# The high and low part of the normalised activations, moved from VectorE to ScalarE and GpSimd

## The chip, the cores and the metric

The kernel runs on the 8 cores of one Trainium2 chip. Two cores work on one sequence of the batch of four: each computes the first feed-forward and the keys of the whole sequence of 1024 tokens, and then about half of the queries, 640 tokens, through attention and the second feed-forward. The metric is the time of one execution on the device, in microseconds (us), of the slowest core. The cores exchange nothing. The engines of a core are TensorE (PE; its weight loads are PEld), VectorE (DVE), ScalarE (ACT), GpSimd (POOL) and SyncE (SP, which issues DMAs). Each runs its own list of instructions in order, and they wait for one another by semaphores.

## What is computed

Three residual branches, each after a normalisation: half a feed-forward block, attention with binarised weights, and the same feed-forward block again. The change is in the feed-forward block, which has two layers and runs twice:

```python
def _layer(x, wqkv, qs, ksc, wo, lg, lb, w1, b1, w2, b2):
    h = shift_token(x)
    q, k, v = split(h @ wqkv)
    q = l2norm(q) * qs
    k = l2norm(k) * ksc
    q, k = rotary_xpos(q, k)
    o = local_attention(q, k, v)          # 8 heads, windows of 64, one window back
    x = x + o @ wo
    h = shift_token(x)
    mu, var = h.mean(-1), h.var(-1)
    h = (h - mu) / jnp.sqrt(var + 1e-05) * lg + lb      # the second normalisation
    h = h @ w1 + b1
    a, g = jnp.split(h, 2, axis=-1)
    h = a * jax.nn.gelu(g, approximate=False)
    return x + h @ w2 + b2
...
x = x + 0.5 * ffn(layernorm(x))
x = x + attention(layernorm(x))
x = x + 0.5 * ffn(layernorm(x))
```

The products with w1 are made of three products each: activations and weights are split in a high part (rounded to the format fp32r) and a low part (what is left), and high times high, high times low weight and low times high are added up.

## The kernel before

`ffn_phase` runs one feed-forward block. It is called twice: as f0 for 8 tiles of 128 tokens and as f1 for 5 tiles. Activations lie with the 128 channels on the partitions and tokens along the free dimension. Work is laid out in steps. In step `s` the tile `x` is projected and rotated, the tile before it (`n`) gets its scores, and the one before that (`d`) its softmax and its output. Behind them come groups of two tiles (256 columns; the first group of each layer of f1 has one tile, 128 columns): in the step where `plan.group(step, 0)` gives a group `first`, its attention output is added, its channels are centred, squared, averaged, and scaled; in the next step, as `second`, it goes through w1, gelu, gate and w2. There are 4 groups in each of 2 layers of f0, and 3 in each of f1: 14 groups in all.

Nothing plans the order: each engine's block loops over the steps and calls the same small functions in an order written by hand, and that order is what the engine executes. What the change touches:

- VectorE, `scale_centred` (L1139, L1141): waits for the reciprocal deviation (`rstd_ready`, from ScalarE's `deviation`, L1005 and L1007), multiplies the centred values in PSUM by it, once into `hn_high` (rounded, `hn_split`) and once into `hn` (`hn_ready`). `rest_of_normed` (L1145) subtracts the two into `hn_low` (`hn_staged`). Then VectorE goes on with `add_probs` (L1114, L1119) of the next step, which waits for ScalarE's exponentials (L973), `rotate` (L1081, L1088), which waits for ScalarE's squares (L939), and `gate` (L1151), which waits for the products with w1 and for ScalarE's `gelu` (L1013).
- ScalarE in such a step: ..., `deviation`, `exponentials` (L973), `evict_outputs` (L987, writes oT), and in the next step `squares` (L939), `evict_qk` (L968), the load of the table for gelu, `gelu` (L1013).
- GpSimd: `divide` (L670), `rest` (L660), `add` (L678) and `normalise` (L688) of the newest tile; nothing of the groups. In steps without a new tile VectorE does the division (L670 too).
- TensorE, `gated` (L843, L844, L846): the first of three chunks waits for `hn_ready`, makes the two products with `hn_high`, waits for `hn_staged` and makes the one with `hn_low`. It follows the transposes of queries and keys (`turn_qk`, L755) in TensorE's order. The second chunk often uses the same PSUM bank as the first, and waits for its gate.

The normalisations of the fourteen groups start on VectorE (first row of L1139) at 84.4, 106.8, 129.8, 152.5, 174.7, 197.2, 217.8 and 233.1 us in f0, and at 481.9, 503.8, 524.9, 547.8, 567.5 and 582.9 in f1. At 233.1 and 582.9 a group is alone: no tile is left beside it. In f0, ScalarE and VectorE also do the first normalisation of the attention branch in such late steps (L172 to L185).

## Time and profile before

| | us |
|---|---|
| median of 3 runs | 591.79 (590.46 to 592.6) |
| the profiled execution | 595.91 |
| its span on the slowest core (core 5) | 594.1 |
| spans of the 8 cores | 582.2 to 594.1 |
| VectorE busy | 402.6 (68%) |
| ScalarE busy | 348.4 (59%) |
| GpSimd busy | 188.2 (32%) |
| TensorE busy | 455.8 (77%) |

The first feed-forward fills the span from about 33 to 240 us, the attention branch the middle, and the second feed-forward the time from about 441 us to the end. Times in the rows are microseconds from the start of the span; a row gives the start, the duration, the engine, the line, the operation, what is written and read, and in brackets how long the engine had been idle before it and what released it. A duration can overlap the next instruction's, as the engines are pipelined. "Busy" counts these durations, not whether anybody waited for them.

### The profile page before, as it was taken

The numbers are of one execution on the slowest core, as the hardware profiler recorded it, in microseconds if no ns is written. First come the engines' busy times: TensorE is split into PE (matmuls) and PEld (weight loads), VectorE is DVE, ScalarE is ACT, GpSimd is POOL, SyncE is SP. The second block draws the span as 40 slices with busy tenths as digits, with TensorE's granted clock in tenths as the row PEclk, the third lists the DMA queues.
The fourth block names the chain that finished last, engine by engine and source line by source line (L and its number), as shares of the span: only waits on it lengthen the run. The fifth ranks groups of instructions, "written<-read, shape, count | busy, mean of one in ns | idle before, by whom it ended". The sixth has DMA issues, their size and how long they took to land. (4 is left out here: it accounts for less than half of the span.)

```text
span 594.1 us, 10971 instructions; the slowest of 8 cores (582.2 to 594.1 us)
## 1 busy us (share of the span) xinstructions
PE 455.8 (77%) x4280; PEld 288.7 (49%) x4280; DVE 402.6 (68%) x610; ACT 348.4 (59%) x570; POOL 188.2 (32%) x137
## 2 busy tenths in 40 slices
PE   5057899999999887525039999999966898888875
PEld 2045677777777665301013333433233676666654
DVE  3066888988888874758029989886027688768852
ACT  3035586877887867400016676676834477676763
POOL 9004885666665700420000000000002655145400
PEclk9658899999999999858559999999979799998996
DMA  7244001001001000121110000000001010010000
GB/s 184 13 114 122 19 21 36 10 20 35 22 19 29 19 1 2 55 85 81 79 45 1 2 2 1 1 0 2 1 2 36 19 29 19 12 26 19 11 5 19
DMA packets 13737, 18.08 MB, mean 30 GB/s; under 512 B 3868, under 2 KB 9158, under 8 KB 13470
## 3 DMA queue, kind: packets, MB, share of 16 engines
q1 hardware_dynamic: 13350, 17.33, 10.5%
q0 software_dynamic: 336, 0.04, 0.6%
q8 instruction: 35, 0.57, 0.4%
q14 instruction: 16, 0.13, 0.1%
HBM read 9.41 MB, written 1.61 MB: 19 GB/s over the span
## 5 line engine op out<-in xcount | busy, mean ns | idle before, releaser
L1645 ACT ACTIVATE att_probs<-psum 128x512 f32<-128x512 f32 (+1 forms) x128 | 83.2, 702 | 91.0 <-PE psum L1597 90.8
L1663 DVE TENSOR_REDUCE att_neg_half<-psum 128x1 f32<-128x512 f32 x160 | 102.5, 685 | 43.7 <-PE psum L1579 42.7
L660 POOL TENSOR_TENSOR f_h_low<-xs,f_h_high 64x256 fp32r<-64x256 f32 x16 | 11.3, 703 | 228.1 <-ACT f_h_high L933 227.6
L1597 PE MATMUL psum<-Q,K 128*128 128x256 bf16 (+1 forms) x256 | 47.4, 305 | 28.8 <-DMA Q<-att_m_rows 28.2
L678 POOL TENSOR_TENSOR f_rot<-f_rot 128x1024 f32<-128x1024 f32 x24 | 57.0, 2375 | 35.9 <-DVE f_rot L1088 35.3
L1579 PE MATMUL psum<-K,Q 128*128 128x512 bf16 x160 | 56.2, 410 | 15.6 <-DMA Q<-q_parts 13.7
L707 PE MATMUL psum<-wqkv_high,f_h_high 128*128 128x512 f32 x72 | 36.8, 510 | 30.6 <-DVE f_h_low L660 23.1
L688 POOL TENSOR_TENSOR f_rot<-f_rot,f_rnorm 128x512 f32<-128x512 f32 x48 | 51.6, 1095 | 24.0 <-ACT f_rnorm L961 21.7
L670 POOL TENSOR_TENSOR f_rot<-f_rot,f_inverse 128x1024 f32<-128x1024 f32 x21 | 39.8, 1896 | 43.2 <-DVE f_inverse L1119 43.2
L1597 PEld LDWEIGHTS psum<-Q,K 128*128 128x128 bf16 x256 | 22.6, 99 | 53.0 <-issue 30.6
L1607 PE MATMUL psum<-att_probs,vq 128*9 128x256 f32 (+1 forms) x512 | 46.9, 438 | 0.5 <-ACT att_probs L1645 0.5
L1114 DVE TENSOR_REDUCE f_total<-f_rot 128x8 f32<-128x1024 f32 x26 | 31.6, 1216 | 10.8 <-ACT f_rot L973 10.8
L1579 PEld LDWEIGHTS psum<-K,Q 128*128 128x128 bf16 x160 | 15.9, 100 | 47.3 <-DVE att_neg_half L1663 25.5
L1081 DVE TENSOR_TENSOR f_rot<-psum,tab 128x1024 f32<-128x1024 f32 x26 | 31.3, 1203 | 11.1 <-ACT f_sq L939 11.0
L755 PE MATMUL psum<-ident,f_rot 128*128 128x128 f32 x208 | 32.5, 294 | 7.7 <-POOL f_rot L688 6.2
L979 ACT ACTIVATE f_probsT<-psum 128x1024 f32<-128x1024 f32 x26 | 26.6, 1023 | 18.3 <-PE psum L784 18.3
L968 ACT ACTIVATE f_qkT<-psum 128x1024 f32<-128x1024 f32 x26 | 26.7, 1028 | 14.0 <-PE psum L755 14.0
L707 PEld LDWEIGHTS psum<-wqkv_high,f_h_high 128*128 128x128 f32 x72 | 15.3, 213 | 37.6 <-DVE f_h_low L660 24.5
L843 PE MATMUL psum<-f_hn_high,w_high 128*114 128x256 f32 (+1 forms) x84 | 26.4, 314 | 9.2 <-DVE f_u L1151 3.8
L1088 DVE TENSOR_TENSOR f_rot<-psum,tab 128x512 f32<-128x512 f32 x52 | 33.2, 680 | 0.0
L1103 DVE TENSOR_REDUCE f_neg_max<-psum 128x8 f32<-128x1024 f32 x26 | 31.6, 1216 | 1.8 <-PE psum L777 1.5
L1151 DVE SCALAR_TENSOR_TENSOR f_u<-psum,b_all,f_u 114x256 f32<-114x256 f32 (+1 forms) x42 | 19.3, 463 | 19.5 <-ACT f_u L1013 17.7
(175 smaller groups left out, 1146.6 us busy)
## 6 DMA issues: line engine op xcount, KB each, us to landing
f_v_mix<-f_v_cur SPq DMA_DIRECT2D x48, 128.0 KB, 2.3
K<-k_parts SPq DMA_DIRECT2D x3, 576.0 KB
late_base<-in_rot SPq DMA_DIRECT2D x1, 1024.0 KB, 11.0
su_wqkv<-in_L_ffn_wqkv SPq DMA_DIRECT2D x1, 768.0 KB, 7.9
late_wqkv<-in_L_ffn_wqkv SPq DMA_DIRECT2D x1, 768.0 KB, 6.5
k_parts<-prj_parts_k SPq DMA_DIRECT2D x3, 256.0 KB, 2.0
late_w<-in_L_ffn_w SPq DMA_DIRECT2D x2, 341.0 KB
Q<-q_parts SPq DMA_DIRECT2D x1, 648.0 KB
```

The costliest lines, as they stand in the source:

```text
L670: ops.tensor_tensor(probs, probs, inverse[:, n.s % 2, :].unsqueeze(2).broadcast_to([P, FH, P]), ALU.mult).then_inc(p_ready, 1)
L678: ops.tensor_tensor(rot[n.s % 4][:, :], rot[n.s % 4][:, :], rot2[n.s % 2][:, :], ALU.add).then_inc(add_done, 1)
L688: ops.tensor_tensor(qk, qk, rnorm[:, n.s % 2, i * FH:(i + 1) * FH].unsqueeze(2).broadcast_to([P, FH, FD]), ALU.mult).then_inc(done, 1)
L707: nc.tensor.matmul(out, high, w_high, start=True, stop=False)
L755: last = nc.tensor.transpose(pair(n)[:, i // 4, (i % 4) * P:(i % 4 + 1) * P], rot[n.s % 4][:, i * P:(i + 1) * P], m.ident[:, :])
L1088: last = nc.vector.tensor_tensor(dst[:, :, :, 32 * i:32 * i + 32], qk[:, :, :, 32 - 32 * i:64 - 32 * i], two[:, :, :, 32 * i:32 * i + 32], ...
L1103: nc.vector.tensor_reduce(most, scores, AX.X, ALU.max, negate=True).then_inc(max_ready, 1)
L1579: last = nc.tensor.matmul(bank[:, :], Q[qc][:, head(j, h), at], K[:, head(j, h), kc * 512:(kc + 1) * 512], start=True, stop=True)
L1597: last = nc.tensor.matmul(e_slot(e)[:, h % 2, 0:columns(qc)], K[:, head(j, h), kt * P:(kt + 1) * P], Q[qc][:, head(j, h), :], start=True, ...
L1607: last = nc.tensor.matmul(O[32 * h:32 * h + DH + 1, 0:columns(qc)], vq[:, kt, head(j, h), :], probs[:, g % 2, h, 0:columns(qc)], start=kt ...
L1645: nc.scalar.activation(probs[:, g % 2, 2 * e:2 * e + 2, 0:columns(qc)], e_slot(e)[:, :, 0:columns(qc)], ACT.Exp, scale=float(DH) ** -0.5). ...
L1663: last = nc.vector.tensor_reduce(neg_half[:, j, row, kc:kc + 1], bank[:, :], AX.X, ALU.max, negate=True)
```

## The change

The high part is no longer made by VectorE's multiplication. VectorE makes `hn` alone. ScalarE copies it into `hn_high`, which rounds it, in a new function `split_normed` that stands between the exponentials and the eviction of the outputs. GpSimd subtracts, in `rest_of_normed`, which stands after the normalisation of the newest tile. TensorE's first chunk waits for `hn_split`, which ScalarE now raises, in place of `hn_ready`.

```diff
             def gated(f, k):
                 if k == 0:
                     pe.wait_ge(m.w1_split, f.layer + 1)
-                    pe.wait_ge(hn_ready, f.n + 1)
+                    pe.wait_ge(hn_split, f.n + 1)
...
+            def split_normed(f):
+                act.wait_ge(hn_ready, f.n + 1)
+                if f.n >= 1:
+                    act.wait_ge(g_ready, f.n * CH)
+                nc.scalar.activation(hn_high[:, 0:f.width], hn[:, 0:f.width], ACT.Copy).then_inc(hn_split, 1)
...
                 if n and not (step == 1 and late_weights):
                     exponentials(n)
+                if first:
+                    split_normed(first)
                 if d and not (second and not late):
                     evict_outputs(d)
...
             def scale_centred(f):
                 dve.wait_ge(rstd_ready, f.n + 1)
-                if f.n >= 1:
-                    dve.wait_ge(g_ready, f.n * CH)
-                nc.vector.tensor_tensor(hn_high[:, 0:f.width], g_half(f), hn[:, 0:f.width], ALU.mult).then_inc(hn_split, 1)
-                dve.wait_ge(hn_split, f.n + 1)
                 nc.vector.tensor_tensor(hn[:, 0:f.width], g_half(f), hn[:, 0:f.width], ALU.mult).then_inc(hn_ready, 1)
-
-            def rest_of_normed(f):
-                dve.wait_ge(hn_ready, f.n + 1)
-                nc.vector.tensor_tensor(hn_low[:, 0:f.width], hn[:, 0:f.width], hn_high[:, 0:f.width].bitcast(FP32),
-                                        ALU.subtract).then_inc(hn_staged, 1)
...
                 if first:
                     scale_centred(first)
-                    rest_of_normed(first)
...
+            def rest_of_normed(f):
+                pool.wait_ge(hn_split, f.n + 1)
+                if f.n >= 1:
+                    pool.wait_ge(g_ready, f.n * CH)
+                nc.gpsimd.tensor_tensor(hn_low[:, 0:f.width], hn[:, 0:f.width], hn_high[:, 0:f.width].bitcast(FP32),
+                                        ALU.subtract).then_inc(hn_staged, 1)
+
             for step in steps:
                 x, before, d = plan.tile(step), plan.tile(step - 1), plan.tile(step - 2)
-                early = plan.staged(step, False)
+                first, early = plan.group(step, 0), plan.staged(step, False)
...
                     normalise(pool, nc.gpsimd, x)
+                if first:
+                    rest_of_normed(first)
```

In the order of VectorE, at the group whose normalisation starts at 106.8 us: tab is a table of the rotation that is made here, total the sum of the probabilities, u the gelu and then the gated values. Before:

```order
L225 TENSOR_TENSOR tab<-late_base,late_scales 128x1024
L1139 TENSOR_TENSOR f_hn_high<-psum,f_hn 128x256
L1141 TENSOR_TENSOR f_hn<-psum,f_hn 128x256
L1145 TENSOR_TENSOR f_hn_low<-f_hn,f_hn_high 128x256
L1114 TENSOR_REDUCE f_total<-f_rot 128x8
L1119 RECIPROCAL f_inverse<-f_total 128x8
L1081 TENSOR_TENSOR f_rot<-psum,tab 128x1024
L1088 TENSOR_TENSOR f_rot<-psum,tab 128x16x32 x2
L1151 SCALAR_TENSOR_TENSOR f_u<-psum,b_all,f_u 114x256
```

and with the change, where the lines have other numbers:

```order
L225 TENSOR_TENSOR tab<-late_base,late_scales 128x1024
L1145 TENSOR_TENSOR f_hn<-psum,f_hn 128x256
L1122 TENSOR_REDUCE f_total<-f_rot 128x8
L1127 RECIPROCAL f_inverse<-f_total 128x8
L1089 TENSOR_TENSOR f_rot<-psum,tab 128x1024
L1096 TENSOR_TENSOR f_rot<-psum,tab 128x16x32 x2
L1150 SCALAR_TENSOR_TENSOR f_u<-psum,b_all,f_u 114x256
```

Two of three instructions between the table and the sum are gone.

In the order of ScalarE at the same group: rot holds the probabilities, oT the attention outputs, sq the squares of the new tile, qkT the turned queries and keys. Before:

```order
L1005 ACTIVATE f_hn<-psum,eps 128x256
L1007 ACTIVATE f_hn<-f_hn 128x256
L973 ACTIVATE f_rot<-f_rot 128x1024
L987 ACTIVATE f_oT<-psum 128x4x128
L939 ACTIVATE f_sq<-psum 128x1024
L968 ACTIVATE f_qkT<-psum 128x1024
L1013 ACT_TABLE_LOAD
L1013 ACTIVATE f_u<-psum,b_all 114x256
```

and with the change:

```order
L1005 ACTIVATE f_hn<-psum,eps 128x256
L1007 ACTIVATE f_hn<-f_hn 128x256
L973 ACTIVATE f_rot<-f_rot 128x1024
L1013 ACTIVATE f_hn_high<-f_hn 128x256
L987 ACTIVATE f_oT<-psum 128x4x128
L939 ACTIVATE f_sq<-psum 128x1024
L968 ACTIVATE f_qkT<-psum 128x1024
L1019 ACT_TABLE_LOAD
L1019 ACTIVATE f_u<-psum,b_all 114x256
```

The copy into hn_high stands ahead of oT, and with it ahead of the squares, qkT, the table load and the first gelu.

In the order of GpSimd, at the same group (the second of the phase), the difference is one row, between the normalisation of the newest tile and the next division:

```order
 L678 TENSOR_TENSOR f_rot<-f_rot 128x1024
 L688 TENSOR_TENSOR f_rot<-f_rot,f_rnorm 128x512 x2
+L1232 TENSOR_TENSOR f_hn_low<-f_hn,f_hn_high 128x256
 L670 TENSOR_TENSOR f_rot<-f_rot,f_inverse 128x1024
 L660 TENSOR_TENSOR f_h_low<-xs,f_h_high 64x256 x2
```

The subtraction now stands there, and the division of the next step waits in the queue behind it.

## Rows read from the trace of the kernel before

**Rows 1.** The page: busy time, share of the span, instructions.

```profile
PE 455.8 (77%) x4280; PEld 288.7 (49%) x4280; DVE 402.6 (68%) x610; ACT 348.4 (59%) x570; POOL 188.2 (32%) x137
```

**Rows 2.** Instructions of the tile f_hn: duration ns min/median/max, first and last start, forms.

```profile
L1007 ACT ACTIVATE f_hn<-f_hn x14: 309/417/417, 83.4 to 582.4; 128x256 f32<-128x256 f32 x12, 128x128 f32<-128x128 f32 x2
...
L1145 DVE TENSOR_TENSOR f_hn_low<-f_hn,f_hn_high x14: 358/425/623, 85.3 to 583.8; 128x256 fp32r<-128x256 f32 x12, 128x128 fp32r<-128x128 f32 x2
```

**Rows 3.** Groups of GpSimd by shape: count | busy us, mean ns | idle before.

```profile
L660 POOL TENSOR_TENSOR f_h_low<-xs,f_h_high 64x256 fp32r<-64x256 f32 x16 | 11.3, 703 | 228.1 <-ACT f_h_high L933 227.6
...
L273 POOL TENSOR_TENSOR wqkv_low<-late_wqkv,wqkv_high 128x512 fp32r<-128x512 f32 x3 | 4.1, 1373 | 0.0
```

**Rows 4.** Timeline of 105.8 to 112.6, group at 106.8: start, duration, instruction, [idle].

```profile
105.85 0.42 ACT L1007 ACTIVATE f_hn<-f_hn 128x256 f32<-128x256 f32 x1
106.18 1.04 ACT L973 ACTIVATE f_rot<-f_rot 128x1024 f32<-128x1024 f32 x1
106.85 0.41 DVE L1139 TENSOR_TENSOR f_hn_high<-psum,f_hn 128x256 fp32r<-128x256 f32 x1
...
107.13 0.60 ACT L987 ACTIVATE f_oT<-psum 128x512 f32<-128x512 f32 x1
...
108.09 1.21 DVE L1114 TENSOR_REDUCE f_total<-f_rot 128x8 f32<-128x1024 f32 x1
...
110.56 1.28 DVE L1088 TENSOR_TENSOR f_rot<-psum,tab 128x512 f32<-128x512 f32 x2
...
110.91 0.47 ACT L1013 ACTIVATE f_u<-psum,b_all 114x256 f32<-114x256 f32 x1
...
111.75 0.47 DVE L1151 SCALAR_TENSOR_TENSOR f_u<-psum,b_all,f_u 114x256 f32<-114x256 f32 x1
...
112.28 0.37 PE L843 MATMUL psum<-f_hn_high,w_high 128*114 128x256 f32 x1 [0.72 <-DVE f_u L1151]
```

**Rows 5.** Timeline of 174.5 to 180, the group at 174.7.

```profile
175.56 0.60 ACT L987 ACTIVATE f_oT<-psum 128x512 f32<-128x512 f32 x1
...
179.31 0.47 ACT L1013 ACTIVATE f_u<-psum,b_all 114x256 f32<-114x256 f32 x1
...
179.88 0.48 DVE L1151 SCALAR_TENSOR_TENSOR f_u<-psum,b_all,f_u 114x256 f32<-114x256 f32 x1
```

**Rows 6.** Timeline of 486.5 to 487.2, first gate of the group at 481.9.

```profile
486.91 0.35 DVE L1151 SCALAR_TENSOR_TENSOR f_u<-psum,b_all,f_u 114x128 f32<-114x128 f32 x1 [0.25 <-ACT f_u L1013]
```

**Rows 7.** Timeline of 153 to 154, group at 152.5: eviction of oT.

```profile
153.40 0.60 ACT L987 ACTIVATE f_oT<-psum 128x512 f32<-128x512 f32 x1 [0.93 <-PE psum L803]
```

**Rows 8.** Timeline of 217.6 to 222, the group at 217.8.

```profile
217.67 1.04 ACT L973 ACTIVATE f_rot<-f_rot 128x1024 f32<-128x1024 f32 x1
...
219.05 1.21 DVE L1114 TENSOR_REDUCE f_total<-f_rot 128x8 f32<-128x1024 f32 x1
...
221.81 0.44 PE L784 MATMUL psum<-ident,f_rot 128*128 128x128 f32 x2 [0.74 <-DVE f_rot L670]
```

**Rows 9.** Timeline of 567 to 572, the group at 567.5.

```profile
567.34 1.04 ACT L973 ACTIVATE f_rot<-f_rot 128x1024 f32<-128x1024 f32 x1
...
568.93 1.21 DVE L1114 TENSOR_REDUCE f_total<-f_rot 128x8 f32<-128x1024 f32 x1
```

**Rows 10.** Timeline of 233 to 235.2, the last group of f0.

```profile
233.11 0.42 DVE L1139 TENSOR_TENSOR f_hn_high<-psum,f_hn 128x256 fp32r<-128x256 f32 x1 [3.79 <-ACT f_hn L1007]
...
233.47 0.42 ACT L180 ACTIVATE ln_rstd<-ln_log_var 128x256 f32<-128x256 f32 x1
...
234.14 0.35 PE L843 MATMUL psum<-f_hn_high,w_high 128*114 128x256 f32 x1 [1.59 <-DVE f_hn L1141]
...
234.50 0.37 PE L846 MATMUL psum<-f_hn_low,w_high 128*114 128x256 f32 x1
```

**Rows 11.** Busy by windows: stretch, length, PE, PEld, DVE, ACT, POOL, PEclk, DMA, GB/s.

```profile
234.00:237.00 3.00, 2.86 (x20) 2.47 (x20) 1.69 (x4) 2.46 (x4) 0.00 (x0) 1.00 0.00 0
583.80:588.10 4.30, 4.20 (x19) 4.24 (x20) 1.71 (x4) 1.30 (x4) 0.00 (x0) 0.50 0.12 34
```

## The prediction

> **What bounds the kernel now.** I read the page's busy shares first, then the operations on the tile f_hn, then the timeline around each of the fourteen places where they stand. No engine is full: TensorE 77%, VectorE 68%, ScalarE 59%, GpSimd 32% [rows 1]. The share of GpSimd invites the change; whether VectorE's time is worth anything is for the timeline to say. A group of tokens is normalised in one step ("first") and gated in the next ("second"). The chain that sets the pace of the steady steps runs through both: x1 is added, VectorE works without a pause through rotation, sums, maximum, shift, normalisation, sum of probabilities and next rotation up to the first gate (L1151); TensorE waits for that gate before the second gated product (idle 0.72) [rows 4]; then gelu, gate, gelu, gate alternate between the engines. So the start of the first gate is what to follow. It has two releasers: VectorE itself, and the first gelu of ScalarE, which ends at 110.91 + 0.47 = 111.38, only 0.37 before the gate starts at 111.75 [rows 4]. ScalarE runs without a pause from the exponential at 106.18 to that gelu (oT, squares, qkT, table load, gelu). In the group at 174.7 that slack is already 0.10 (179.31 + 0.47 against 179.88) [rows 5], and in that at 481.9 the gate waits for the gelu (idle 0.25) [rows 6].
>
> **The change, part by part.**
>
> Removed from VectorE: the high product and the low subtraction, 0.42 us each in a group of 256 columns [rows 2, 4], so some 0.84 per group, 14 groups: 11.4 us of work, two of the groups being half as wide. What comes behind them, the sum of probabilities (L1114), needs the exponential. At 106.18 + 1.04 = 107.22 that is done, so L1114 could start at 107.3 instead of 108.09, 0.8 earlier [rows 4]. Of this no more than 0.37 - 0.03 = 0.34 can reach the gate, even were ScalarE not touched.
>
> Added to ScalarE: one Copy of 128x256, SBUF to SBUF. Its nearest row is the Exp of the same shape, L1007, 0.42 (0.31 in half width) [rows 2]; the instruction behind that one started 0.33 after it (105.85 to 106.18) [rows 4]. So 0.33 to 0.42, lower value taken where the engine runs on, and nothing below 0.33, as no row of that size is below. It stands between the exponential and the eviction of oT. In the group at 106.8 hn is there at 106.85 + 0.41 + 0.04 = 107.30; ScalarE would have gone on at 107.13 [rows 4], so it waits 0.17 and then copies: oT, and all that is queued behind it on ScalarE (squares, qkT, table load, gelu), comes 0.50 to 0.59 later. The gelu then ends at 111.88 to 111.97 and the gate starts at 111.91 to 112.00, against 111.75: **0.2 lost** where the removed work promised a gain. Three groups have this form, since VectorE does weight or table work ahead of the normalisation (84.4, 106.8, 129.8): 3 x 0.2 = 0.6. The later qkT also holds back the scores on TensorE by 0.55, which its idle time of 0.72 before the second gated product covers [rows 4].
>
> Where VectorE waits for the deviation instead, hn is ready before the exponential ends, and the copy costs its 0.33 alone; the slack to the gate is 0.10 - 0.03: 0.3 lost at 174.7 [rows 5]. I take 0.3 and 0.2 for the two wide groups of this form (174.7, 197.2; the second has rotation and sums in the other order) and 0.25 for the two half-wide ones (481.9, where no slack is left [rows 6], and 547.8): 1.0.
>
> Where oT waits for TensorE anyway the copy is free, and the gate is held by the gelu, so the saving is idle too. At 153.40 oT had been waited for 0.93 [rows 7], and the copy would be over by 152.49 + 0.42 + 0.04 + 0.42 = 153.4. Three groups (152.5, 503.8, 524.9) at nothing. That cover is gone on a core whose TensorE comes earlier; then each costs 0.3.
>
> Two groups have no new tile beside them (217.8, 567.5). There VectorE also divides the probabilities, and TensorE waits for that (idle 0.74) [rows 8]. The exponential ends at 217.67 + 1.04 = 218.71, so L1114 starts at 218.74, not 219.05: 0.3 gained. In the other it ends at 567.34 + 1.04 = 568.38 against a start at 568.93; 0.5 gained [rows 9]. Together **0.8 gained**. The gated products of those steps get their operands later, but have until the transposed probabilities to catch up.
>
> Moved to GpSimd: the subtraction. The nearest row is L660, the same subtraction of 64 partitions x 256 columns, 0.70; a subtraction of 512 columns took 1.37 [rows 3], half of which is 0.69. I take 0.70, with 0.6 to 1.0 as bounds. GpSimd waits in its queue for hn_split; behind it stands the next division, which waits for VectorE's inverse in any case. In steady steps TensorE has the transposes and two high products ahead of the low one; that hides it. In the two last groups (233.1, 582.9) nothing does. At 233.1: hn is there at 233.53, but ScalarE still runs L180 from 233.47 and the copy starts at 233.84, ends at 234.26; 0.07 to GpSimd, 0.70, 0.07 to TensorE gives 235.1 for the low product which was at 234.50: **0.6 lost** [rows 10]. At 582.9 no L180 stands in the way, and TensorE runs its products at 0.50 of its clock, 1.2 GHz (4.20 us for 19) [rows 11], so it reaches the low one later by itself: 0.2 lost. Together 0.8.
>
> The weight against this move, from the Trainium skill (GPSIMD Engine Reference, 8. Key points): for elementwise work VectorE is about twice as fast. By it the subtraction would cost 2 x 0.42 = 0.85, an estimate from that page, and the two last groups 0.15 more each, which makes the sum 0.3 larger. The row of L660 is what I go by.
>
> TensorE waits for hn_split where it waited for hn_ready: the first by the copy, the second by VectorE's second product. In the steady steps both lie before the transposes end. Free.
>
> **Sum**: 0.6 + 1.0 + 0 - 0.8 + 0.8 = 1.6 us longer. The profiled execution took 595.91 (span 594.1 with 1.8 around it) and would take 597.5; the median of the three runs is 591.79, 4.1 below it, so 593.4 is the forecast, 0.27% above. Its bounds: copy at 0.33 or 0.42 (0.1 in each of seven groups), subtraction 0.6 or 1.0, cover at the three free groups kept or lost (0.9): 592.2 to 594.9. A measurement of this kernel tells about 0.3%, that is 1.8 us, from no change.
>
> **The rivals.**
>
> VectorE is the bound after all. That is the case if ScalarE's delay is not passed on to the gate, from less than 0.34 on. If the copy found a pause, the three groups would gain 0.34 each, the four nothing, and with -0.8 and +0.8 the sum is 1.0 shorter: 590.8, still within 0.3%. Were the gelu not late either, the three would gain 0.8 each and the four 0.3, which makes 2.4 + 1.2 + 0.8 - 0.8 = 3.6 shorter: 588.2, **faster**. For it speaks VectorE's unbroken work before the gate; against it the 0.37 and 0.10 of slack, and the idle 0.25.
>
> The full delay is carried, **slower**. If the slack at the gate is used up by something else, the three groups lose 0.55 and the four 0.35, 1.65 + 1.4 in place of 1.6: with the tails 593.4 + 1.45 = 594.8. It decides from where scores, not the gate, hold the second gated product, that is from a delay above 0.72; the trace leaves 0.17 to that.
>
> The clock of the last products of the first feed-forward. They run at the full clock, 2.4 GHz, after an idle time of 1.59 [rows 10], while those of the second feed-forward ran at half. 20 operations at full clock took 2.86 us, which is 2.6 for 18, against 19 in 4.20 at half, 4.0 for 18 [rows 11]. An idle time longer by 0.3 to 0.6 could tip them: 1.4 more, 594.8, slower. The Trainium skill (TensorE: Matmul & The Clock Gate, Part 1) says that the reduced clock is the default and activity releases it; the rows at both levels agree, but not on which side of it this idle time falls.
>
> Nothing is seen: ScalarE and GpSimd hide what they take, and VectorE's saving is idle time: the 590.8 to 591.8 of the first rival's mild form.
>
> **Chances.** Forecast 0.50, of which 0.36 falls within 0.3% (below 593.6) and 0.14 above it. Copy hidden, 590.8 to 591.8: 0.14. VectorE the bound, 588.2: 0.06. Full delay, 594.8: 0.18. Clock or a dearer subtraction, 594.8: 0.12. So faster 0.06, same 0.50, slower 0.44. The range of 590.6 to 595.4 leaves out the fast rival and the far ends of the slow ones.
>
> **What would show it.** In the profile after, VectorE should have some 11 us less work and longer idle before L1150, ended by the gelu; the sum of probabilities should start with the end of the exponential. ScalarE should show fourteen copies of 0.42 or 0.31, and oT 0.5 later after the exponential in the first three groups, 0.33 in the next. GpSimd's subtraction should take 0.7. The two groups with the division should be shorter by 0.3 and 0.5, the last products start 0.3 later in the first feed-forward and hold at the first low one. I am wrong if the interval from one normalisation to the next in the steady steps does not grow by 0.2 to 0.3, or if the idle time before the gate stays VectorE's own.

## The result, and the profile after

Seven runs of the changed kernel have a median of 593.82 us (593.18 to 594.93), seven of the kernel before 591.28 (589.26 to 592.6). The medians differ by 2.5 us; the ratio of the runs is 1.0035, with a 95% interval of 1.0018 to 1.0052, which makes 2.1 us (1.1 to 3.1) for the change. Forecast were 593.4 and 0.27% on 591.79, range 590.6 to 595.4. Medians are of all runs, while a ratio, which is not their quotient, leaves out executions in which the cores of one die ran longer at a lower clock. The profiled execution took 594.62, its span is 592.8. The one of before took 595.91, but up to its first normalisation it had spent 4.6 us more on that core (ScalarE's first rounding, ahead of all that the change touches, starts at 31.7 there and at 27.2 after), so the two spans are not compared; distances from one normalisation to the next are.

The page of the kernel after, busy time of each engine and the group of the gate:

```profile
PE 460.3 (78%) x4280; PEld 290.2 (49%) x4280; DVE 390.3 (66%) x582; ACT 352.9 (60%) x584; POOL 197.5 (33%) x151
...
L1150 DVE SCALAR_TENSOR_TENSOR f_u<-psum,b_all,f_u 114x256 f32<-114x256 f32 (+1 forms) x42 | 19.4, 464 | 24.9 <-ACT f_u L1019 24.9
```

Against [rows 1], VectorE has lost 12.3 us of work, ScalarE has 4.5 more and GpSimd 9.3 more. The gate is L1150 now, the gelu L1019. All 24.9 us of idle time ahead of the gate end with the gelu, as the prediction wanted to see; before the change it was 19.5 us, 17.7 of them ended by the gelu.

The operations on the tile f_hn after (duration ns min/median/max, first and last start), for [rows 2]:

```profile
L1145 DVE TENSOR_TENSOR f_hn<-psum,f_hn x14: 291/424/426, 79.8 to 581.3; 128x256 f32<-128x256 f32 x12, 128x128 f32<-128x128 f32 x2
...
L1013 ACT ACTIVATE f_hn_high<-f_hn x14: 294/401/418, 80.3 to 581.7; 128x256 fp32r<-128x256 f32 x12, 128x128 fp32r<-128x128 f32 x2
...
L1232 POOL TENSOR_TENSOR f_hn_low<-f_hn,f_hn_high x14: 457/728/740, 80.8 to 582.2; 128x256 fp32r<-128x256 f32 x12, 128x128 fp32r<-128x128 f32 x2
```

In the wide groups the copy takes 0.40 to 0.42, the subtraction 0.73 on GpSimd. The timeline of the steady group that answers to [rows 4] (start, duration, instruction, [idle]); it stands 4.43 us earlier here:

```profile
101.42 0.42 ACT L1007 ACTIVATE f_hn<-f_hn 128x256 f32<-128x256 f32 x1
...
101.75 1.04 ACT L973 ACTIVATE f_rot<-f_rot 128x1024 f32<-128x1024 f32 x1
...
102.82 1.22 DVE L1122 TENSOR_REDUCE f_total<-f_rot 128x8 f32<-128x1024 f32 x1
102.86 0.42 ACT L1013 ACTIVATE f_hn_high<-f_hn 128x256 fp32r<-128x256 f32 x1
103.18 0.58 ACT L987 ACTIVATE f_oT<-psum 128x512 f32<-128x512 f32 x1
103.36 0.73 POOL L1232 TENSOR_TENSOR f_hn_low<-f_hn,f_hn_high 128x256 fp32r<-128x256 f32 x1
...
106.91 0.47 ACT L1019 ACTIVATE f_u<-psum,b_all 114x256 f32<-114x256 f32 x1
...
107.48 0.48 DVE L1150 SCALAR_TENSOR_TENSOR f_u<-psum,b_all,f_u 114x256 f32<-114x256 f32 x1 [0.35 <-ACT f_u L1019]
...
108.02 0.37 PE L843 MATMUL psum<-f_hn_high,w_high 128*114 128x256 f32 x1 [0.59 <-DVE f_u L1150]
```

Read it from the start of L1007. The sum of probabilities begins 1.40 later, right behind the exponential, where it began 2.24 later [rows 4]: VectorE does gain its 0.84. The eviction of oT is at 1.76 against 1.28, 0.48 late, since the copy stands ahead of it. The gelu inherits 0.43 of that (5.49 against 5.06), and the gate starts at 6.06 against 5.90: 0.16 late, with 0.35 of idle VectorE ahead of it. What the change gave VectorE goes into this wait and into the one for ScalarE's squares ahead of the rotation (0.43 of idle time ahead of L1089, none before the change).

The last group of the first feed-forward after, for [rows 10], and its products, for [rows 11]:

```profile
230.44 0.40 ACT L1013 ACTIVATE f_hn_high<-f_hn 128x256 fp32r<-128x256 f32 x1
...
230.91 0.73 POOL L1232 TENSOR_TENSOR f_hn_low<-f_hn,f_hn_high 128x256 fp32r<-128x256 f32 x1 [14.56 <-ACT f_hn_high L1013]
...
230.98 0.34 PE L843 MATMUL psum<-f_hn_high,w_high 128*114 128x256 f32 x1 [1.79 <-ACT f_hn_high L1013]
...
231.69 0.37 PE L846 MATMUL psum<-f_hn_low,w_high 128*114 128x256 f32 x1 [0.25 <-POOL f_hn_low L1232]
```

The same kernel by windows (length, then busy us of PE, PEld, DVE, ACT, POOL, the granted clock, DMA share, GB/s):

```profile
231.60:235.20 3.60, 3.51 (x17) 3.51 (x18) 0.97 (x2) 1.48 (x3) 0.04 (x1) 0.56 0.00 0
```

TensorE waits 1.79 instead of 1.59, then 0.25 once more for the low part, and behind that its granted clock is 0.56 of full speed in this stretch where [rows 11] had 1.00: nearly all at 1.2 GHz. From the end of L1007 to the output xs this group takes 7.85 us on this core against 5.94 before.

### The profile page after: what moved, and what is told of

Its sections match the earlier page's. It is cut to its first block and busy times, and to the rows that moved or that the text cites. A ratio compares the mean times of both kernels' runs of the same rounds, so it can differ in the third digit from the quotient of the medians.

```text
span 592.8 us, 10983 instructions; the slowest of 8 cores (587.4 to 592.8 us)
## 1 busy us (share of the span) xinstructions
PE 460.3 (78%) x4280; PEld 290.2 (49%) x4280; DVE 390.3 (66%) x582; ACT 352.9 (60%) x584; POOL 197.5 (33%) x151
## 5 line engine op out<-in xcount | busy, mean ns | idle before, releaser
L660 POOL TENSOR_TENSOR f_h_low<-xs,f_h_high 64x256 fp32r<-64x256 f32 x16 | 11.2, 701 | 228.2 <-ACT f_h_high L933 227.7
L1586 PE MATMUL psum<-K,Q 128*128 128x512 bf16 x160 | 58.3, 424 | 14.8 <-DMA Q<-q_parts 14.8
L707 PE MATMUL psum<-wqkv_high,f_h_high 128*128 128x512 f32 x72 | 36.5, 506 | 26.3 <-DVE f_h_low L660 18.7
L1122 DVE TENSOR_REDUCE f_total<-f_rot 128x8 f32<-128x1024 f32 x26 | 31.7, 1217 | 14.2 <-ACT f_rot L973 14.2
L1089 DVE TENSOR_TENSOR f_rot<-psum,tab 128x1024 f32<-128x1024 f32 x26 | 31.5, 1212 | 13.9 <-ACT f_sq L939 13.7
L1150 DVE SCALAR_TENSOR_TENSOR f_u<-psum,b_all,f_u 114x256 f32<-114x256 f32 (+1 forms) x42 | 19.4, 464 | 24.9 <-ACT f_u L1019 24.9
L1111 DVE TENSOR_REDUCE f_neg_max<-psum 128x8 f32<-128x1024 f32 x26 | 31.7, 1218 | 1.8 <-PE psum L777 1.5
L939 ACT ACTIVATE f_sq<-psum 128x1024 f32<-128x1024 f32 x26 | 26.4, 1017 | 9.6 <-PE psum L709 7.0
## 6 DMA issues: line engine op xcount, KB each, us to landing
late_base<-in_rot SPq DMA_DIRECT2D x1, 1024.0 KB, 12.3
```

The costliest lines, as they stand in the source:

```text
L707: nc.tensor.matmul(out, high, w_high, start=True, stop=False)
L1111: nc.vector.tensor_reduce(most, scores, AX.X, ALU.max, negate=True).then_inc(max_ready, 1)
L1586: last = nc.tensor.matmul(bank[:, :], Q[qc][:, head(j, h), at], K[:, head(j, h), kc * 512:(kc + 1) * 512], start=True, stop=True)
```

## Distances

For every kernel I measured, on each of the eight cores, the time from the end of L1007 in one group to its end in the next. For the last group of each feed-forward the distance runs to its output xs (first) or to the end of the span (second). Below is the difference to the kernel before, taken core by core, and of the eight differences the median; one profiled execution each, in us. Columns 84.4 to 217.8 and 481.9 to 567.5 are the groups by their start in the profile before. "Steady" is the sum of the columns of the groups with a new tile beside them: 84.4 to 197.2 in the first feed-forward, 481.9 to 547.8 in the second.

| | 84.4 | 106.8 | 129.8 | 152.5 | 174.7 | 197.2 | 481.9 to 547.8 | steady | 217.8 | 567.5 | last, first | last, second | sum | measured |
|---|---|---|---|---|---|---|---|---|---|---|---|---|---|---|
| forecast | .2 | .2 | .2 | 0 | .3 | .2 | .5 | 1.6 | -.3 | -.5 | .6 | .2 | 1.6 | |
| after | .20 | .30 | .29 | 0 | .28 | .07 | .26 | 1.40 | .10 | -.62 | 1.82 | .30 | 3.0 | +2.1 |
| e1 | .18 | .30 | .30 | 0 | .28 | .07 | .38 | 1.51 | .10 | -.01 | .08 | -.02 | 1.7 | +0.7 |
| e2 | -.24 | -.13 | -.38 | 0 | 0 | -.22 | .08 | -.89 | -.02 | -.50 | .95 | .31 | -0.2 | -0.2 |
| e3 | .18 | .30 | .30 | 0 | .28 | .08 | .62 | 1.76 | .12 | -.72 | -.01 | .16 | 1.3 | +0.8 |
| e4 | .18 | .30 | .30 | 0 | .28 | .07 | .41 | 1.54 | .32 | -.66 | 1.69 | .30 | 3.2 | +3.0 |
| e5 | .18 | .30 | .30 | 0 | .29 | .07 | .41 | 1.55 | -.32 | -.72 | 1.67 | .30 | 2.5 | |
| e7 | .18 | .30 | .29 | 0 | .28 | .08 | .39 | 1.52 | .10 | -.65 | .54 | -1.07 | 0.4 | |
| e8 | -.25 | -.13 | -.38 | 0 | .01 | -.21 | .35 | -.61 | -.02 | -.47 | 0 | 0 | -1.1 | -0.9 |
| e11 | -.24 | -.13 | -.37 | .01 | 0 | -.21 | .36 | -.58 | -.32 | -.52 | -.01 | -1.19 | -2.6 | -4.6 |
| e12 | .01 | 0 | 0 | 0 | 0 | 0 | .11 | .12 | -.01 | -.17 | -.01 | -1.27 | -1.3 | -1.1 |

"Sum" adds steady, the two groups with a division and the two last. "Measured" is the ratio of the timed runs applied to the kernel before; its interval is about 1 us to either side, 1.5 for e11 and 1.7 for e12. The two columns agree within that but for e11. Two distances scatter among kernels that do the same there: that from the group at 524.9 from -0.07 to 0.28 (the change, e1, e3, e4, e5, e7), and that at 567.5 from -0.17 to 0.09 where nothing is changed (e6, e9, e10, e12). So sums are good to some 0.4. A last group also depends on chance: whether TensorE runs it at 2.4 or at 1.2 GHz differs between the cores of one execution. Counting the cores at 1.2 GHz in the last group of the first feed-forward: 3 of 8 before, 7 of 8 after.

## The experiments

**e1: the copy alone.** Kernel before, and a copy on ScalarE where the change puts one.

```diff
+            def copy_only(f):
+                act.wait_ge(hn_split, f.n + 1)
+                nc.scalar.activation(spare[:, 0:f.width], hn_high[:, 0:f.width].bitcast(FP32), ACT.Copy)
...
                     exponentials(n)
+                if first:
+                    copy_only(first)
                 if d and not (second and not late):
                     evict_outputs(d)
```

> The kernel before, with one more instruction per group: ScalarE copies hn_high into a spare tile at the place of the new copy, after the same wait. Nothing is taken from VectorE, nothing goes to GpSimd, nobody reads the spare tile. Theory (ScalarE's place ahead of oT sets the loss of the steady steps): the distances from one normalisation to the next grow as in the changed kernel, 0.2, 0.3, 0.3, 0, 0.3, 0.1 us in the first feed-forward, and the step at 567.5 shows no gain of 0.5; the sum is 1.2 in the first feed-forward up to its last group, 0.3 to 0.4 for that group by the later table load, and 0.5 to 1.0 in the second: 2 to 3 us over the kernel before. Rival (the loss comes from GpSimd's late low part or from the new waits of TensorE): the distances stay within 0.05 of the kernel before, and the time within 1 us of it.

Measured: 593.01 (ten runs) against 592.01, ratio 1.0011, interval 0.9993 to 1.0029. The distances say more than the time: those of the steady steps are those of the change to 0.02 up to the group at 217.8. Its ScalarE and the gate in the same group, core 5:

```profile
100.58 1.04 ACT L974 ACTIVATE f_rot<-f_rot 128x1024 f32<-128x1024 f32 x1
101.69 0.42 ACT L1012 ACTIVATE f_spare<-f_hn_high 128x256 fp32r<-128x256 f32 x1
102.01 0.58 ACT L988 ACTIVATE f_oT<-psum 128x512 f32<-128x512 f32 x1
...
106.31 0.48 DVE L1158 SCALAR_TENSOR_TENSOR f_u<-psum,b_all,f_u 114x256 f32<-114x256 f32 x1
```

oT begins 1.43 after the exponential, as after the change (103.18 - 101.75), and the gate 5.73 after it, again as after the change (107.48 - 101.75). So VectorE with 0.84 more work per group is no later at the gate. ScalarE's queue alone sets the loss of the steady steps; what was taken from VectorE is worth nothing there. Of the time I had expected more, 2 to 3 us: the later table load was to cost 0.3 to 0.4 in the last group of the first feed-forward and the second feed-forward 0.5 to 1.0, and they show 0.08 and some 0.4.

**e2: the subtraction alone.** VectorE keeps both products, GpSimd subtracts, ScalarE is as before.

```diff
-                    rest_of_normed(first)
...
+            def rest_of_normed(f):
+                pool.wait_ge(hn_ready, f.n + 1)
+                if f.n >= 1:
+                    pool.wait_ge(g_ready, f.n * CH)
+                nc.gpsimd.tensor_tensor(hn_low[:, 0:f.width], hn[:, 0:f.width], hn_high[:, 0:f.width].bitcast(FP32),
+                                        ALU.subtract).then_inc(hn_staged, 1)
```

> The kernel before, with the subtraction alone moved to GpSimd; VectorE still makes the high part and hn, ScalarE has no copy. Theory: with ScalarE left alone, VectorE's 0.42 does reach the first gate, up to the slack of 0.34 against the gelu: the distances shrink by 0.3 in the three groups with table work ahead (0.4 where the slack allows), by 0.1 at 174.7 and 0.0 to 0.1 at 481.9 and 547.8; the groups with the division gain 0.3 and 0.4, of which the one of the first feed-forward may be lost to another wait; the two last groups lose 0.3 each. Sum 0.5 to 1.5 us less than before, 3 less than the changed kernel. Rival (GpSimd's low part holds TensorE in steady steps too): distances grow by 0.1 to 0.3 as in the changed kernel and the time is at or above the kernel before.

Measured: 592.52 (ten runs), ratio 0.9997, interval 0.9978 to 1.0015. The same group on core 5:

```profile
100.30 1.04 ACT L973 ACTIVATE f_rot<-f_rot 128x1024 f32<-128x1024 f32 x1
101.24 0.59 ACT L987 ACTIVATE f_oT<-psum 128x512 f32<-128x512 f32 x1
...
101.91 0.73 POOL L1228 TENSOR_TENSOR f_hn_low<-f_hn,f_hn_high 128x256 fp32r<-128x256 f32 x1
...
105.60 0.48 DVE L1146 SCALAR_TENSOR_TENSOR f_u<-psum,b_all,f_u 114x256 f32<-114x256 f32 x1
```

The gate is 5.30 after the exponential, where it was 5.57 before. With ScalarE left alone the relief of VectorE counts, and 0.89 are gained over the steady steps, 0.50 at 567.5. At 217.8 only 0.02 are gained, although the sum of probabilities starts 0.3 earlier there too, and ScalarE has no copy. The last groups take the gain back: the low part is there 0.35 later than VectorE's was, and 6 of 8 cores run the first feed-forward's last products at half clock (more on these six below). I had expected a sum of 0.5 to 1.5 less than before. So the two halves of the change have opposite signs in the steady steps: GpSimd's half pays there and costs latency at the end, ScalarE's costs in the steady steps.

**e3: the change but for the last groups.** Groups with no tile beside them (`not plan.tile(f.end - 1) and not plan.tile(f.end - 2)`) take VectorE's three operations as before; shown are VectorE's lines and ScalarE's.

```diff
+                if first and alone(first):
+                    rest_of_normed(first)
...
-                if first:
+                if first and not alone(first):
                     split_normed(first)
```

> The changed kernel, with the last group of each feed-forward (the one with no tile beside it) on the old path, all on VectorE. Theory: what those two groups cost is the longer way over ScalarE and GpSimd, 0.6 and 0.2 by their latency, and where a core's TensorE falls to half its clock through the longer idle time, some 1.2 to 1.4 more; the last group of the first feed-forward, from its deviation to its output, is back at the kernel before on every core whose clock there is that of before. The time falls by 0.8 to 2 us against the changed kernel. Rival (the half clock there has to do with how the cores lie in time, not with the idle time added): the latency part of 0.6 comes back, the clock's 1.2 stays on most cores.

Measured: 592.73 (ten runs), ratio 1.0013, interval 0.9997 to 1.0029. The first feed-forward's last group is at 5.94 to 5.95 on all eight cores. The rest of the change stays as it was. So with the short path back the half clock of the changed kernel is gone, too. By the times, the last groups hold 1.3 of the change's 2.1 us (each of the two figures is good to about 1 us); by the distances, 2.0.

**e4: the variance of the attention branch later.** The group at 217.8 did not gain its 0.3. The timeline after, for [rows 8]:

```profile
215.27 1.22 DVE L1122 TENSOR_REDUCE f_total<-f_rot 128x8 f32<-128x1024 f32 x1 [0.52 <-ACT f_rot L973]
...
218.04 1.09 PE L784 MATMUL psum<-ident,f_rot 128*128 128x128 f32 x8 [0.20 <-DVE f_rot L670]
218.40 0.88 DVE L1150 SCALAR_TENSOR_TENSOR f_u<-psum,b_all,f_u 114x256 f32<-114x256 f32 x2 [0.42 <-ACT f_u L1019]
...
219.53 0.41 DVE L372 COPY att_w<-psum 128x256 f32<-128x256 f32 x1
...
220.00 1.12 PE L165 MATMUL psum<-ln_sq,mean_ones 128*128 128x512 f32 x2 [0.16 <-DVE att_w L372]
...
221.05 0.34 PE L803 MATMUL psum<-f_probsT,f_v_mix 128*64 128x64 f32 x4
```

The exponential starts at 214.20. The transposes L784 come 3.84 later, against 4.14 in [rows 8]: the 0.3 was there. But L165 begins 5.80 later, and in the kernel before, where this row stands, 5.78 later:

```profile
223.45 1.03 PE L165 MATMUL psum<-ln_sq,mean_ones 128*128 128x512 f32 x2
```

L165, the variance for the attention branch that stands in TensorE's queue ahead of the outputs L803, waits for VectorE's copy L372; that stands behind two gates, and those wait for the gelu. This wait does not need ScalarE's copy: in e2 L165 starts 0.1 earlier and the gain is 0.02. The copy makes the gelu and the gates later, which adds the 0.10 that e1, too, loses there. The theory of e4 was that moving L165 behind the outputs frees them.

```diff
-                if early_norm:
-                    early_norm.tensor_variance(pe, step)
                 if d:
                     outputs(d, step)
+                if early_norm:
+                    early_norm.tensor_variance(pe, step)
```

> The changed kernel, with one thing moved on TensorE: in the step of the last but one group of the first feed-forward the variance matmul of the attention branch's normalisation (L165) goes behind the outputs of the newest probabilities. Theory (that matmul waits for VectorE's copy of the weights, which waits in its queue for the gates, which wait for the later gelus; it is what ate the 0.3 that the earlier division brought): the distance from the normalisation at 217.8 to the next falls from 0.1 above before to 0.3 below it, 0.4 or more less than in the changed kernel; the whole time by about as much. Rival (the 0.3 is lost elsewhere on that way, in the eviction or in the clock): no change in that distance.

Measured: 594.61 (ten runs), ratio 1.005, interval 1.003 to 1.0071. The distance grew by 0.32 in place of falling. TensorE in e4:

```profile
220.07 0.34 PE L803 MATMUL psum<-f_probsT,f_v_mix 128*64 128x64 f32 x4 [0.57 <-issue]
...
221.16 1.12 PE L165 MATMUL psum<-ln_sq,mean_ones 128*128 128x512 f32 x2
...
222.12 1.46 PE L853 MATMUL psum<-f_u,w 114*128 114x256 f32 x6
```

The outputs do come early now, but L165 no longer fills time in which TensorE waited for ScalarE's transposed probabilities; its 1.1 us stands ahead of the products with w2 (L853) instead. That cure was wrong, and it left the cause untested.

**e5: the weight copy ahead of the gates.** The other way to release L165: both copies of the weights, L370 and L372, go ahead of the first gate in VectorE's queue, else the change as it is. (Their old place, behind the second gate, is not printed.)

```diff
+                if early_norm:
+                    early_norm.keep_weights(dve, step)
                 if second:
                     gate(second, 0)
```

> The changed kernel, with VectorE's two copies of the turned attention weights (L370, L372) ahead of the first two gates of that step instead of behind them. Theory (in the group at 217.8 the 0.3 gained by the earlier division is lost because L165 on TensorE waits for those copies, they for the gates, and the gates for gelus that ScalarE's copy has made later): L165 starts right behind the gated products, and the distance from the normalisation at 217.8 to the next falls from 0.1 above the kernel before to 0.1 or 0.2 below it. Rival (the 0.3 goes elsewhere, for example because L165 only fills an idle time that ends with the eviction of the probabilities): the distance stays 0.1 above. Nothing else changes.

```profile
219.19 1.09 PE L784 MATMUL psum<-ident,f_rot 128*128 128x128 f32 x8 [0.21 <-DVE f_rot L670]
219.39 0.41 DVE L372 COPY att_w<-psum 128x256 f32<-128x256 f32 x1
219.72 0.86 DVE L1150 SCALAR_TENSOR_TENSOR f_u<-psum,b_all,f_u 114x256 f32<-114x256 f32 x2
...
220.82 1.02 PE L165 MATMUL psum<-ln_sq,mean_ones 128*128 128x512 f32 x2
...
221.77 0.34 PE L803 MATMUL psum<-f_probsT,f_v_mix 128*64 128x64 f32 x4
```

L165 starts 1.63 after L784 and waits for nobody, where it was 1.96 after the change. The distance is 0.32 below that of the kernel before, so the gain of 0.3 exists and was taken by the wait for L372. e11 below shows the same without ScalarE's copy: -0.32 at 217.8, where e8, which differs there only by the place of the two copies, has -0.02. (One run, 595.93; of the time of one run nothing is concluded.)

**e6, e9, e10: what tips the clock.** Kernel before, in the last groups only: e6 one more product on VectorE ahead of its own, e9 one more between hn and the low subtraction, e10 two more ahead. Their results are read by nobody. e9 copies the wait of e2, without GpSimd in it. The first piece is that of e6 (e10 has it twice, the second time into hn_low), the second that of e9.

```diff
+                if alone(f):
+                    nc.vector.tensor_tensor(spare[:, 0:f.width], g_half(f), hn[:, 0:f.width], ALU.mult)
...
+                if alone(f):
+                    nc.vector.tensor_tensor(spare[:, 0:f.width], hn[:, 0:f.width], hn[:, 0:f.width], ALU.mult)
```

> The kernel before, with one more product of 256 columns on VectorE ahead of the two of the last group of each feed-forward; its result goes to a spare tile that nobody reads. No work on ScalarE or GpSimd. Theory (any longer idle time of TensorE there tips its clock, whoever causes it): the last group of the first feed-forward, from its deviation to its output, takes 5.94 + 0.45 = 6.4 us where the clock stays full and 7.6 to 7.9 where it falls, and it falls on most cores, six or more of eight, against three of eight in the kernel before. Rival (the fall of the clock in the changed kernel is chance, or belongs to its other engines' work): about as many cores at half clock as before, three of eight, the rest at 6.4.

> The kernel before, with one more product of 256 columns (of hn with itself, into a spare tile) on VectorE between hn and the low part of the last group of each feed-forward. TensorE's first two gated matmuls come as before, the low one 0.35 later, with no work on GpSimd or ScalarE: the shape of the wait in the kernel with the subtraction moved, where six of eight cores fell to half clock, while a delay of the same size ahead of all gated matmuls left seven of eight at the full one. Theory (it is the wait inside the first products that tips the clock): six or more cores take 7.5 us from deviation to output in the first feed-forward, the rest 6.3. Rival (GpSimd's part in it, or chance): three of eight or fewer at half clock.

> The kernel before, with two more products of 256 columns on VectorE ahead of the two of the last group of each feed-forward (one result is overwritten, one is not read). TensorE waits some 0.8 longer there in one piece. Theory (only the length of TensorE's idle time counts, and 0.34 was too little): most cores at half clock, 8.0 us from deviation to output in the first feed-forward. Rival (a wait in one piece does not tip it): most at 6.7, full clock.

Measured (single runs of 592.4, 593.81 and 593.84), by the last group of the first feed-forward, from the end of L1007 to xs:

| kernel | wait added | cores at 1.2 GHz | us at 2.4, at 1.2 |
|---|---|---|---|
| before | none | 3 of 8 | 5.95, 7.29 to 7.38 |
| e1, e3, e8 | none | 4, 0, 3 of 8 | 5.95, 7.26 to 7.45 |
| e6 | 0.34, in one piece | 1 of 8 | 6.28, 7.42 |
| e9 | 0.34, ahead of the first low product | 6 of 8 | 6.29, 7.34 to 7.66 |
| e2 | 0.35, ahead of the first low product | 6 of 8 | 6.30, 7.50 to 7.61 |
| e10 | 0.66, in one piece | 6 of 8 | 6.60, 7.67 to 7.86 |
| after, e4, e5 | 0.57, in two pieces | 7, 8, 8 of 8 | 6.51, 7.53 to 8.01 |

Half clock costs 1.0 to 1.5 us in such a group. With no wait added it comes on 10 of 32 cores, with 0.57 or more on 29 of 32. In e10 the wait is VectorE's alone and six cores fell, so it takes neither GpSimd nor ScalarE.

The count of cores alone misleads for e2 and e9, since the traces also have the moment at which the granted clock fell. Counted from the end of L1007, the first product starts at 1.06 and the first low one is due at 1.42 where nothing is added. The ten falls without an added wait are at 0.91 to 1.41, and none follows within these products. In e2 five of the six are at 1.07 to 1.30, before its added wait could begin; its first product on core 1 runs as slowly as that of a core of the kernel before that fell:

```profile
225.75 0.52 PE L843 MATMUL psum<-f_hn_high,w_high 128*114 128x256 f32 x1 [1.59 <-DVE f_hn L1141]
```

The sixth is at 2.24. In e9 they are at 1.22, 1.27, 1.42, 1.44, 2.37 and 2.46. After the change all seven are later than 1.45, in e4, e5 and e10 7, 8 and 3, in e6 one. So later falls, which no core without an added wait had, come on 25 of 32 cores with 0.57 or more and on 4 of 24 with 0.34 or 0.35. In e6 I had counted on most cores falling and one did; that the place of a wait of this length makes a difference, these runs do not show.

**e7 and e12: TensorE kept busy in that wait.** The change (e7) and the kernel before (e12), each with four matmuls of 512 columns in the last groups ahead of the gated products, into a free bank; nobody reads them.

```diff
+                if second and alone(second):
+                    for _ in range(4):
+                        nc.tensor.matmul(m.bank[4][:, :], m.wqkv_high[:, 0, 0:P], m.wqkv_high[:, 0, 0:512], start=True, stop=True)
                 if second:
                     gated(second, 0)
```

> The changed kernel, with four more matmuls of 512 columns (a result that nobody reads, in a free bank) on TensorE just ahead of the gated products of the last group of each feed-forward, in the time in which it waits for the normalisation. Theory (the clock falls because TensorE idles there): with some 1 us of the idle time of 1.8 filled, the last group of the first feed-forward takes 6.5 us on all or nearly all cores instead of 7.7 to 7.8; that of the second, where the clock was already at half before the wait, gains less or nothing, and loses up to 0.3 if the added matmuls run at half clock into the time of the gated ones. Rival (the clock there does not answer to that wait): 7.7 to 7.8 on most cores as before.

> The kernel before, with the four matmuls that nobody reads alone. Theory (TensorE's clock in the last groups answers to what fills its wait): the last group of the first feed-forward at 5.94 on all eight cores and that of the second at 9.9 to 10.0 instead of 11.3; nothing else moves; 1.4 us less on all cores and 1.3 more on those that were at half clock: 0.2 to 0.4% in the time. Rival (the clock follows how the cores lie in time): some cores stay at 7.3.

The timeline of e7, core 5, where L890 are the four and L847 is the first product:

```profile
227.27 1.28 PE L890 MATMUL psum<-wqkv_high 128*128 128x512 f32 x4
...
229.42 0.34 PE L847 MATMUL psum<-f_hn_high,w_high 128*114 128x256 f32 x1 [0.86 <-ACT f_hn_high L1020]
```

Its windows in both last groups, core 3:

```profile
230.00:233.50 3.50, 3.23 (x22) 2.56 (x21) 1.15 (x3) 2.69 (x5) 0.50 (x1) 1.00 0.00 0
580.00:584.00 4.00, 3.66 (x22) 2.45 (x20) 1.73 (x4) 2.71 (x4) 0.00 (x0) 1.00 0.02 4
```

e7 took 589.70 (one run), e12 590.41, ratio 0.9981, interval 0.9953 to 1.0009. With 1.28 us of work in the wait the idle time ahead of L847 is 0.86, the granted clock is 1.00 and the group takes 6.48 to 6.50 on all eight cores of e7: the added latency of 0.54 is left, the clock's 1.3 are gone. That shows that 1.82 is two things. (Of the time of one run nothing is concluded.) e12 has 5.94 to 5.95 there on all eight cores, and 9.62 to 10.15 in the second feed-forward, both about as expected. I had expected little or nothing of the second feed-forward's last group in e7. It fell from some 11.3 to 10.1. There the four matmuls run at half clock, and so do the first products; here on core 3:

```profile
576.80 2.05 PE L890 MATMUL psum<-wqkv_high 128*128 128x512 f32 x4
578.73 0.53 PE L847 MATMUL psum<-f_hn_high,w_high 128*114 128x256 f32 x1
```

The clock rises among the products, and from 580 on it is 1.00; over all of them it is 0.77 to 1.00 on the eight cores of e7 and 0.71 to 0.98 on those of e12, against 0.50 to 0.52 before.

**e8 and e11: what pays, put together.** e8 moves the subtraction to GpSimd only where a tile stands beside the group (e2 with the condition of e3). e11 is e8 with e5's move of L372 and e7's four matmuls. So neither puts anything on ScalarE. Of e8 the first piece is VectorE's, the second GpSimd's.

```diff
                     scale_centred(first)
+                if first and alone(first):
+                    rest_of_normed(first)
...
+                if first and not alone(first):
+                    rest_of_normed(first)
```

> The kernel before, with the subtraction moved to GpSimd except in the last group of each feed-forward, which stays on VectorE whole. Theory: the distances are those of the kernel with the subtraction moved (0.24, 0.13, 0.38, 0, 0, 0.22, 0.02 shorter in the first feed-forward; 0.5 shorter at 567.5 in the second), and the last groups are those of the kernel before, 5.94 us at full clock: 1.0 + 0.5 = 1.5 us less than before, 0.25%. Rival (the clock takes it back somewhere else, or other engines were hiding it): within 0.5 us of the kernel before.

> The version that the runs so far point to: the kernel before, with the subtraction on GpSimd except in the last group of each feed-forward, the two copies of the attention weights ahead of the gates, and four matmuls that nobody reads ahead of the gated products of the last groups. Theory: 1.0 less in the steady steps of the first feed-forward, 0.3 less in its group with the division, 0.5 less in that of the second; the last group of the first at 5.94 on all cores, and that of the second at some 9.9 instead of 11.3: 3.2 us less than before on a core that was at full clock, 4.5 on one that was not; 0.5 to 0.8% in the time. Rival (the parts hinder each other, or the slowest core is set by something outside these steps): less than 0.3%.

Measured: e8 592.18 (ten runs) against 592.4, ratio 0.9985, interval 0.9967 to 1.0004, which can hardly be told from no change; its distances show a gain in the steady steps (0.61) and at 567.5 (0.47), and nothing lost in the last groups; 1.5 us had been expected. e11 588.24 (585.47 to 590.72, six runs) against 592.44, ratio 0.9923, interval 0.9898 to 0.9948: some 4.6 us (3.1 to 6.0) faster than the kernel before, and so better than both kernels. Its busy times:

```profile
PE 459.8 (78%) x4273; PEld 292.1 (50%) x4288; DVE 395.7 (67%) x598; ACT 348.8 (59%) x570; POOL 195.9 (33%) x149
```

The table's distances explain 2.6 of the 4.6. The median of the cores is blind to cores that ran at half clock before; the time goes by the slowest core, and if that is such a one it gains 1.3 more with the matmuls. In the profiled execution of the kernel before it was not (core 5 ran this group at 2.4 GHz), so the gap stays open.

## Why the prediction was right or wrong

**What bounds the kernel: right.** The gate waits for the gelu, not for VectorE (24.9 of 24.9 us of its idle time), and e1 and e2 take the two apart: the copy alone costs what the change costs in the steady steps. No run puts the copy in another place of ScalarE's queue, so that part of the cost is shown for this place, not for the move to ScalarE as such. The rivals in which VectorE is the bound fell: the steady steps lost 1.40.

**The steady steps: right in mechanism and sum, 1.40 against 1.6, not in each term.** Taken at 0.2, the group at 84.4 lost 0.20, but those at 106.8 and 129.8 lost 0.30 and 0.29. The gate is 0.16 late in the first of these, as worked out; the rest arises behind it. The rows of the kernel after:

```profile
107.69 0.41 ACT L933 ACTIVATE f_h_high<-xs 64x256 fp32r<-64x256 f32 x1
...
108.25 1.41 POOL L660 TENSOR_TENSOR f_h_low<-xs,f_h_high 64x256 fp32r<-64x256 f32 x2 [1.99 <-ACT f_h_high L933]
...
109.72 0.50 PE L707 MATMUL psum<-wqkv_high,f_h_high 128*128 128x512 f32 x1
```

Behind the gelu ScalarE rounds the next input (L933), GpSimd subtracts (L660) and TensorE projects it (L707), 8.30 after the start of L1007. Before, the same product was 8.02 behind the L1007 of [rows 4]:

```profile
112.25 1.42 POOL L660 TENSOR_TENSOR f_h_low<-xs,f_h_high 64x256 fp32r<-64x256 f32 x2 [0.74 <-ACT f_h_high L933]
...
113.87 0.48 PE L707 MATMUL psum<-wqkv_high,f_h_high 128*128 128x512 f32 x1
```

This chain hangs on ScalarE and is 0.42 late: its subtractions end 8.24 after the start of L1007, where it was 7.82. Before, L707 came 0.20 behind their end, in the queue behind TensorE's transposes; now it comes 0.06 behind, so that 0.14 of slack are used up and 0.28 are left. In e1 L707 is at 8.30 too. In e2, with the chain as before (7.80), it is at 7.86: there the gate's 0.27 become 0.16. The group at 84.4 has no such chain behind its gate and lost only the 0.2. The step that missed is the one that ended the count at the gate. At 174.7 the 0.3 was right (0.28), at 197.2 the 0.2 was 0.07: there the second gated product waits for VectorE's rotation (idle 1.09 before, 0.89 after), not for the gate. The second feed-forward's two were 0.16 and 0.17 against 0.25. The three groups called free cost 0, 0 and -0.07.

**The groups with a division: one right, one wrong.** At 567.5 the gain was 0.62 for 0.5 (0.62 to 0.72 in the five kernels that have the change there); its sum of probabilities starts right with the end of the exponential, as worked out. At 217.8 the step failed that read "the gated products of those steps get their operands later, but have until the transposed probabilities to catch up": it asked only who waits for the products, not what stands in VectorE's queue behind the gates. L372 does, TensorE's L165 waits for it, and the group cost 0.10 in place of gaining 0.3. e5 and e11 show it, and e2 that the gain is lost there even with ScalarE's queue as it was.

**The last groups: the latency right, the clock not in the forecast.** Added latency is 0.57 (6.51 against 5.94 on the core at full clock, 0.54 in e7) for 0.6, and 0.30 for 0.2 in the second. The subtraction took 0.73, near the 0.70 from L660's row, and below the estimate of 0.85 worked out from the Trainium skill. Against 0.42 on VectorE it is 1.7 times as long, where the Trainium skill (GPSIMD Engine Reference, 8. Key points) has VectorE about twice as fast for elementwise work: roughly so here. The clock was a rival with a chance of 0.12, and it came about: 7 of 8 cores in place of 3, which adds 1.25 to the median core. The step that failed is its weight: I took one core at 2.4 GHz [rows 10, 11] for the state of all, while three of the eight were at 1.2 already in that profile. That the reduced clock is the default and work releases it (the Trainium skill, TensorE: Matmul & The Clock Gate, Part 1) agrees with e7 and e12, where work in the wait kept the last group of the first feed-forward at 1.00 on all cores and raised that of the second from 0.50 to 0.7 or more.

**The sum.** 1.6 became 1.40 (steady) - 0.52 (divisions) + 0.87 (latency) + 1.25 (clock) = 3.0 on the median core, and the timed runs have 2.1 (1.1 to 3.1). The forecast of 1.6 came near although the 1.25 of the clock is not in it. The time goes by the slowest core, and such a core loses nothing to the clock in an execution where it ran at half clock already; that may be why the runs show less than 3.0, but it was not measured, and 3.0 is still inside their interval. So the time forecast is nearer than its working, in part by luck: of the two signs in the groups with a division one was wrong, and the second largest term of the measured sum was a rival's. (The lower bound of 592.2 is 0.3 below what the terms listed for it give, 593.4 - 0.7 - 0.2 = 592.5.)

## What to carry to other kernels

An engine's busy share does not tell what its time is worth: look for what releases the step that the others wait for, and follow every instruction queued behind the place where the moved work goes, on the engine that gives and on the one that takes, past the first meeting point. Put moved work on an engine that is not the critical releaser, or behind what it releases. At the end of a stage nothing hides a longer way through other engines, and the wait can cost TensorE its clock as well: keep the short path there, and fill the wait with matmuls that nobody reads. Alone that was 1.1 us here (e12), which its interval does not tell from nothing; what it does to the last groups the distances show.

## What was not expected of the hardware

Cores of one execution take the same stretch at different clocks: before the change all eight had 1.59 us of idle TensorE ahead of the products, released by the same instruction, and five went on at 2.4 GHz (5.95 us), three at 1.2 (7.3). The first product of the kernel before on core 0, then on core 7:

```profile
227.65 0.34 PE L843 MATMUL psum<-f_hn_high,w_high 128*114 128x256 f32 x1 [1.59 <-DVE f_hn L1141]
...
225.45 0.53 PE L843 MATMUL psum<-f_hn_high,w_high 128*114 128x256 f32 x1 [1.59 <-DVE f_hn L1141]
```

On the three cores the clock fell 1.01 to 1.23 us after the end of L1007, about where the products start (1.06); what sets the moment, and why it differs between the cores, stays open. Added waits of 0.57 to 0.66 us gave half clock on 29 of 32 cores, and falls later than on any core without them on 25. With four matmuls, 1.28 us of unread work, there was none on 24 cores (e7, e11, e12) in the first feed-forward, and 1.1 to 1.3 us were gained in the second, where half clock had looked like a fixed property of the place.
